# Query projection and rotary embedding two tiles at a time in a fused attention and feed-forward layer

## The chip, the cores and the metric

The kernel runs on all 8 cores of one Trainium2 chip. The time is the device time of the slowest core in microseconds (us), the median of several executions.

## The reference

One "sandwich" layer on x of shape 4 x 2048 x 2048 in float32: a causal attention with 32 query and 8 key/value heads of 64 columns, rotary embedding on queries and keys, then a feed-forward part with dequantised weights.

```python
def _layernorm(x, eps=1e-5): ...          # no scale, no shift
# attention
q = (x @ wq).reshape(b, s, 32, 64).transpose(0, 2, 1, 3)
k, v = ...                                # 8 heads each, repeated 4 times
q, k = _apply_rope(q, cos, sin), _apply_rope(k, cos, sin)
scores = einsum('bhqd,bhkd->bhqk', q, k) / 8, masked causally
out = einsum('bhqk,bhkd->bhqd', softmax(scores), v) @ wo
# feed-forward, weights int32 in 0..255
Wg = (gate_w - 128) * gate_scale[:, None] # Wu, Wd alike
h = silu(x @ Wg.T) * (x @ Wu.T);  out = h @ Wd.T
# layer
x = x + _layernorm(attention(_layernorm(x)))
x = x + _layernorm(feed_forward(_layernorm(x)))
```

`_apply_rope` takes the even and odd columns e, o of each head and gives e cos - o sin and e sin + o cos.

## The kernel before

Two cores share one of the four batches. Each computes keys and values for all 2048 rows and everything else for its own 1024 rows, which are eight tiles of 128 (two runs of 64 rows each). Five engine programs run beside each other and are kept in order by semaphores alone; each engine takes its instructions strictly in the order in which its program issues them. Everything lies in one hand-planned slab of SBUF and in eight PSUM banks.

Stages by time in the profiled execution: layer norm, key and value projection (to about 203 us), a prologue (to about 232 us), the attention (to about 620 us), output projection, the feed-forward part to the end.

The attention is a list of `NST` = 288 steps: 32 heads of 9 steps, in 8 groups of 4 heads that share one key/value head and one block of 256 columns of wq. A step (`STEPS`) is up to 1024 columns of scores, all pieces that fit two PSUM banks under the causal rule. For step i of the loop at L539

- TensorE computes `scores(i)` (L512) into banks 0/1 or 2/3, then `values(i - LAG)` (L532, LAG = 3) into banks 4 and 5 (chunk 0 and 1 of the own rows), then transposes (L481) and a quarter of a projection tile (L461);
- ScalarE computes exp of step i (`exps`, L752) and, in the step after a chunk of a head is complete, the logarithm and exponential that invert the denominator (`inv_den`, L760 and L764);
- VectorE, one iteration later, multiplies the diagonal pieces by the mask (`masks`, L967; every step of a head but the last has one or two), and multiplies a finished chunk by the inverse denominator (`att`, L975). `att` of chunk 1 of a head comes in iteration 3 of the next head, behind the mask of step 2; chunk 0 in iteration 6.

`values` of a step waits for the step's exp and masks, and where it begins a chunk (chunk 1 in step 2) for `att` of the previous head, which reads the same bank. `scores(i)` waits for exp of step i - 2.

The queries of group g are made beside the attention of group g - 1. `q_slot(g, p)` says at which step the projection of tile p begins (36 steps a group, shifted by `QOFF`); it takes four steps, and QSTART leaves one step in nine without projection. Four steps after its slot, VectorE rotates the tile (`q_rope`, L906): `rope` (L863) does four multiplies out of PSUM into four temporaries, a subtraction and an addition into `qrot`; then a square (L917) into `qsq`, which lies over `eye_f`, and a reduction (L919). After four tiles a product with the greatest key norm (L924) goes to ScalarE, which makes a bound from it (`bound`, L740), and VectorE writes it negated into the 65th column of `qrot` (`q_bound`, L931). Transposes (`q_trs`, at `tr_slot`) turn pairs of tiles, and VectorE copies them to `qT` (`q_ev`, L937).

For g = 0 tile p uses bank p % 4, later tiles banks 6 and 7 in turn; the transposes share 6 and 7 (`TRBANK`), and waits on `q_rd` (tile read out of PSUM) and `q_ev` (transposes copied) keep them apart. The prologue makes all of group 0 and the first 13 steps' share of group 1 before the first scores.

Of the kernel before, what the change touches and what calls it, by code (L numbers as in the profile page):

```python
# [13 lines left out]
OP = mybir.AluOpType  # L14
# [96 lines left out]
def build_nc():  # L111
# [27 lines left out]
    with ExitStack() as top:  # L139

        one = lambda n: top.enter_context(nc.semaphore(n))
        c.s = Sems(*[one(n) for n in SEMS],
                   *[[one(f"{n}{k}") for k in range(m)] for n, m in GROUPS])
        sb = lambda name, shape, dt: top.enter_context(nc.sbuf_tensor(name, shape, dt))

        END = 206976
        slab = sb("slab", [128, END // 2], BF16)

        def vb(off, cols, parts=128):
            return slab[0:parts, off // 2:off // 2 + cols]  # L150

        def vf(off, cols, parts=128):
            return slab[0:parts, off // 2:off // 2 + 2 * cols].bitcast(F32)


        c.kT = vb(0, 16384, 65)
        c.v = vb(32 * KB, 12288)
        c.wk = vb(56 * KB, 8192)
        c.wv = vb(72 * KB, 8192)
        c.xown_t = vb(88 * KB, 16384)  # L160
        c.xt = [vf((120 + 8 * i) * KB, 2048) for i in range(XS)]
        c.l1 = [vb((144 + 4 * i) * KB, 2048) for i in range(2)]
        c.attT = vb(120 * KB, 16384)
        c.wq = [vb((152 + 8 * i) * KB, 4096) for i in range(2)]
        c.fm = [vb((168 + 4 * i) * KB, 2048) for i in range(FS)]
        c.qT = [vb((168 + 8 * i) * KB, 4096, 65) for i in range(2)]
        c.p = [vb((184 + 2 * i) * KB, 1024) for i in range(PS)]
        c.kcos_s = vf(188 * KB, 512)
        c.ksin_s = vf(190 * KB, 512)
        c.kt4 = [vf((194 + i) * KB, 256) for i in range(4)]  # L170
        c.rden = vf(194 * KB, 1024)
        c.ones8 = vf(184 * KB, 128, 8)
        c.kdiag = vf(184 * KB + 512, 8, 8)
        c.kc = vf(184 * KB + 544, 1, 8)
        c.krot = [vb((198 + i) * KB, 512) for i in range(2)]
        c.ksq = vb(200 * KB, 512)
        c.qrot = vb(198 * KB, 264 * NP)

        c.wo = [vb((56 + 16 * i) * KB, 8192) for i in range(4)]
        c.ap = [vf((32 + 8 * i) * KB, 2048) for i in range(2)]  # L180
        c.xo = [vf(152 * KB, 2048), vf(48 * KB, 2048)]
        c.l3 = [vb((184 + 4 * i) * KB, 2048) for i in range(2)]

        c.ln3 = vb(0, 16384)
        c.hdn = vb(32 * KB, 65536)
        c.wg = [vb((160 + 8 * i) * KB, 2048) for i in range(WS)]
        c.wu = [vb((164 + 8 * i) * KB, 2048) for i in range(WS)]
        c.gs = [vb(192 * KB + KB * i, 512) for i in range(4)]
        c.wd = [vb((160 + 4 * i) * KB, 2048) for i in range(DS)]
        c.y = vb(0, 16384)  # L190
        c.dsc_b = vf(192 * KB, 2048)
        c.x2r = [vf((32 + 8 * i) * KB, 2048) for i in range(NP)]
        c.gsc_s = vf(200 * KB, 64)
        c.usc_s = vf(200 * KB + 256, 64)
        c.ystat = vf(200 * KB + 512, 8 * 24)

        c.pview = lambda i, first, dist, n: vb((184 + 2 * i) * KB + 2 * first, n * dist).rearrange(
            "p (a r) -> p a r", a=n)[:, :, 0:64]

        c.nmr = sb("nmr", [128, 2], F32)  # L200
        c.negm = sb("negm", [128, 2], F32)
        c.qt4 = sb("qt4", [128, 512], F32)
        c.qcos_s = sb("qcos_s", [128, 256], F32)
        c.qsin_s = sb("qsin_s", [128, 256], F32)
        c.eye_f = sb("eye_f", [128, 128], F32)

        c.qsq = c.eye_f[:].bitcast(BF16)
        c.eye_b = sb("eye_b", [128, 128], BF16)
        c.mask_s = sb("mask_s", [128, 64], BF16)
        c.stat6 = sb("stat6", [128, 24], F32)  # L210
        c.mv = sb("mv", [128, 4], F32)
        c.lnt = sb("lnt", [128, 2], F32)
        c.rstd = sb("rstd", [128, 2], F32)
        c.epsv = sb("epsv", [128, 1], F32)
        c.knm = sb("knm", [128, 8], F32)
        c.kn8 = sb("kn8", [128, 8], F32)
        c.kmaxb = sb("kmaxb", [128, 8], F32)
        c.q2 = sb("q2", [128, 16], F32)
        c.cg = sb("cg", [128, 16], F32)

        c.ps = [top.enter_context(nc.psum_tensor(n, [128, 1024], F32))
                for n in ("ps01", "ps23", "ps45", "ps67")]
        c.block = top.enter_context(nc.Block())

        @c.block.sync
        def _(e):
            sp_program(c, e)

        @c.block.gpsimd
        def _(e):  # L230
            pool_program(c, e)

        @c.block.tensor
        def _(e):
            pe_program(c, e)

        @c.block.scalar
        def _(e):
            act_program(c, e)

        @c.block.vector
        def _(e):
            dve_program(c, e)
# [5 lines left out]


def q_bank(g, p):
    return p % 4 if g == 0 else 6 + p % 2


def tr_bank(g, pp):
# [126 lines left out]
def pe_program(c, e):  # L382
# [60 lines left out]
    def q_mms(g, p, lo, hi):  # L443
        if lo == 0:
            e.wait_ge(s.wq_in[g % 2], 16 * (g // 2 + 1))
            if g == 0:
                e.wait_ge(s.xt_ev, NX)
                e.wait_ge(s.k_rd, NX)
                if p >= 4:
                    e.wait_ge(s.q_rd, p - 3)  # L450
            else:
                e.wait_ge(s.q_rd, g * NP + p - 1)

                if g == 1 and p == 0:
                    e.wait_ge(s.kt_ev, NX)
                if p == 7:
                    e.wait_ge(s.q_ev, g * 4 + 1)
                elif g > 1 and p in (0, 2, 3):
                    e.wait_ge(s.q_ev, (g - 1) * 4 + (2, 0, 3, 4)[p])
        for dm in range(lo, hi):  # L460
            ins = e.matmul(bank(c, q_bank(g, p))[:, 0:256],  # L461
                           c.xown_t[:, dm * 1024 + p * 128:dm * 1024 + (p + 1) * 128],
                           c.wq[g % 2][:, dm * 256:(dm + 1) * 256], start=(dm == 0), stop=(dm == 15))
        if hi == 16:
            ins.then_inc(s.q_mm, 1)

    def q_trs(g, pp):
        e.wait_ge(s.q_rot, g * 2 + pp // 2 + 1)
        if g == 0:
            e.wait_ge(s.v_ev, NX)  # L470
            if pp >= 2:
                e.wait_ge(s.q_ev, pp - 1)
        else:

            e.wait_ge(s.q_rd, min(g * NP + (6, 7, 9, 10)[pp], NG * NP))
            e.wait_ge(s.q_ev, g * 4 + pp)
        b = bank(c, tr_bank(g, pp), parts=65).bitcast(BF16)
        for pl in range(2):
# [19 lines left out]
    def scores(i):  # L498
# [5 lines left out]
            e.wait_ge(s.q_ev, g * 4 + 4)  # L504
        if i < 2:
            e.wait_ge(s.kt_ev, NX)
            e.wait_ge(s.q_rd, NP)
        else:
            e.wait_ge(s.exp_done, i - 1)
        for b in range(2):  # L510
# [28 lines left out]
    for i in range(-QOFF, NST + LAG):  # L539
        if 0 <= i < NST:  # L540
            scores(i)
        if i == -QOFF + 6:
            q_trs(0, 2)
            q_trs(0, 3)
        if i >= LAG:
# [287 lines left out]
def dve_program(c, e):  # L833
# [69 lines left out]
    k_rope(NX - 1)  # L903


    def q_rope(g, p):  # L906
        e.wait_ge(s.q_mm, g * NP + p + 1)
        if g >= 1:
            e.wait_ge(s.q_tr, (g - 1) * 4 + p // 2 + 1)
        dst = c.qrot[:, p * 264:(p + 1) * 264].rearrange("p (h r) -> p h r", h=4)[:, :, 0:64]  # L910
        own.inc(rope(bank(c, q_bank(g, p))[:, 0:256], 4, c.qcos_s[:, p * 32:(p + 1) * 32],
                     c.qsin_s[:, p * 32:(p + 1) * 32],
                     [c.qt4[:, 128 * k:128 * (k + 1)].rearrange("p (h j) -> p h j", h=4) for k in range(4)],
                     dst, (s.q_rd, g * NP + p + 1)))
        own.wait()
        sq = c.qsq.rearrange("p (h r) -> p h r", h=4)
        own.inc(e.tensor_tensor(out=sq, in0=dst, in1=dst, op=OP.mult))  # L917
        own.wait()
        own.inc(e.reduce_sum(out=c.q2[:, (p % 4) * 4:(p % 4) * 4 + 4], in_=sq, axis=AX))  # L919
        if p % 4 == 3:  # L920
            own.wait()
            if g * 2 + p // 4 >= 1:
                e.wait_ge(s.q_rot, g * 2 + p // 4)
            e.tensor_scalar(out=c.cg[:], in0=c.q2[:], scalar1=c.kmaxb[:, g:g + 1], scalar2=None,  # L924
                            op0=OP.mult).then_inc(s.q2_rdy, 1)

    def q_bound(g, hf):

# [18 lines left out]
    q_rope(0, 0)  # L947
    e.wait_ge(s.kn_b, 1)
    own.inc(e.tensor_copy(out=c.kmaxb[:], in_=bank(c, 7)[:, 0:8]))
    for p in range(1, 5):  # L950
        q_rope(0, p)
    q_bound(0, 0)
    for p in range(5, NP):
        q_rope(0, p)
    q_bound(0, 1)
    q_ev(0, 0)
    q_ev(0, 1)
# [21 lines left out]
    for i in range(-QOFF, NST + LAG + 1):  # L979
        if 1 <= i <= NST:  # L980
            masks(i - 1)
        for ch in range(2):
            h, st = divmod(i - 1 - LAG, 9)
            if i - 1 >= LAG and st == (2, 8)[ch]:
                att(h, ch)
        if i == -QOFF + 7:
            q_ev(0, 2)
            q_ev(0, 3)
        for g in range(1, NG):
# [4 lines left out]
                if i == q_slot(g, 4 * hf + 3) + BOUND + 1:  # L994
                    q_bound(g, hf)
            for p in range(NP):
                if i == q_slot(g, p) + 4:
                    q_rope(g, p)


    def aggr(k):
# [196 lines left out]
```

## Time and profile before

| | |
|---|---|
| median of 3 runs | 2095.2 us |
| fastest, slowest of them | 2094.61, 2379.88 us |
| the profiled execution | 2097.76 us |
| its span, slowest core | 2096.2 us |
| spans of the 8 cores | 2087.4 to 2096.2 us |
| TensorE busy | 1976.2 us |
| VectorE busy | 765.0 us |
| ScalarE busy | 575.4 us |

The span is the time from a core's first to its last instruction. Busy is the time in which an engine had at least one instruction in work; a matmul's record reaches beyond the time after which the next one may start, so that a busy TensorE is not TensorE at its peak. All views below are of the slowest core, and their times count from the start of its span. PE is TensorE (PEld its weight loads), DVE VectorE, ACT ScalarE. In the views by time, equal instructions that follow each other are one line, and a bracket gives the idle time before and what ended it.

### The profile page before, as it was taken

How to read it: one execution, taken by the hardware profiler on the slowest of the kernel's cores; microseconds unless marked ns; L12 is line 12 of the kernel's file. 1: busy time of each engine (PE TensorE's matmuls, PEld its weight loads, DVE VectorE, ACT ScalarE, POOL GpSimd, SP SyncE). 2: the span in 40 equal slices, each digit the busy share in tenths (PEclk: the TensorE clock that was granted, in tenths of full speed). 3: DMA queues.
4: the chain of work that ended last, by engine and by line, in shares of the span. 5: the costliest groups of instructions: out<-in, count | busy, mean ns of one | idle time of the engine just before them, and what ended most of it. 6: DMA issues, size and time to landing. Idle time of an engine off the chain costs nothing.

```text
span 2096.2 us, 28845 instructions; the slowest of 8 cores (2087.4 to 2096.2 us)
## 1 busy us (share of the span) xinstructions
PE 1976.2 (94%) x10500; PEld 975.9 (47%) x10500; DVE 765.0 (36%) x1737; ACT 575.4 (27%) x803; POOL 150.7 (7%) x218
## 2 busy tenths in 40 slices
PE   1799899999989999999999999999999999999977
PEld 0355666666534444444444444444444444444433
DVE  5686766666526832121211212112122102031215
ACT  1354498889982210101101010110101000000003
POOL 1000000000000011111111111011110000000000
PEclk9899999999999999999999999999999999999989
DMA  9330151110346455555455554555445645455475
GB/s 194 123 121 21 21 101 31 33 22 22 51 73 160 141 86 76 81 80 74 72 77 81 80 73 72 79 81 79 72 72 80 107 74 81 72 79 76 75 201 161
DMA packets 39800, 175.82 MB, mean 84 GB/s; under 512 B 4560, under 2 KB 4944, under 8 KB 32880
## 3 DMA queue, kind: packets, MB, share of 16 engines
q0 software_dynamic: 30592, 121.71, 38.5%
q1 hardware_dynamic: 9072, 52.25, 8.2%
q8 instruction: 90, 1.47, 0.3%
q14 instruction: 46, 0.38, 0.1%
HBM read 278.81 MB, written 16.78 MB: 141 GB/s over the span
## 4 chain that ended last, share of the span: by engine, by line
PE 84%; DVE 5%; ACT 4%; issue 3%; DMA 3%; DVEq 0%; SPq 0%; ACTq 0%; POOLq 0%
PE ps L633 21%; PE ps L610 21%; PE ps L600 21%; PE ps L570 5%; PE ps L512 3%; PE ps L532 3%; ACT slab L752 3%; PE ps L461 3%; PE ps L412 3%; PE ps L402 2%; DMA mask_s<-mask 1%; DMA slab<-xb 1%; DMA slab<-wd_p 1%; ACT ps L760 1%; DVE stat L850 1%
## 5 line engine op out<-in xcount | busy, mean ns | idle before, releaser
L600 PE MATMUL ps<-slab 128*128 128x512 bf16 x2048 | 462.9, 379 | 0.0
L610 PE MATMUL ps<-slab 128*128 128x512 bf16 x2048 | 462.9, 379 | 0.0
L633 PE MATMUL ps<-slab 128*128 128x512 bf16 x2048 | 444.3, 380 | 14.9 <-DVE slab L1011 14.9
L1066 DVE SCALAR_TENSOR_TENSOR slab<-ps,slab 128x512 bf16<-128x512 f32 x128 | 96.2, 752 | 699.5 <-PE ps L610 698.8
L633 PEld LDWEIGHTS ps<-slab 128*128 128x128 bf16 x2048 | 200.8, 98 | 258.2 <-issue 18.0
L610 PEld LDWEIGHTS ps<-slab 128*128 128x128 bf16 x2048 | 200.4, 98 | 241.3
L600 PEld LDWEIGHTS ps<-slab 128*128 128x128 bf16 x2048 | 200.3, 98 | 241.5
L808 ACT ACTIVATE slab<-ps,slab 128x512 bf16<-128x512 f32 x128 | 88.0, 687 | 782.8 <-PE ps L600 782.8
L752 ACT ACTIVATE slab<-ps 128x1024 bf16<-128x1024 f32 (+1 forms) x288 | 272.3, 975 | 34.1 <-PE ps L512 29.0
L1011 DVE TENSOR_SCALAR slab<-slab 128x2048 bf16<-128x2048 bf16 x192 | 126.1, 690 | 285.7 <-DMA slab<-wd_p 274.3
L512 PE MATMUL ps<-slab 65*128 65x512 bf16 (+7 forms) x768 | 166.1, 318 | 18.1 <-ACT slab L752 17.6
L532 PE MATMUL ps<-slab 128*128 128x512 bf16 (+7 forms) x768 | 165.4, 317 | 10.0 <-DVE slab L967 9.9
L687 ACT ACTIVATE lnt<-mv,epsv 128x1 f32<-128x1 f32 x40 | 11.9, 298 | 550.6 <-DVE negm L1111 439.9
L461 PE MATMUL ps<-slab 128*128 128x256 bf16 x1024 | 150.0, 276 | 3.7 <-DVE qt L872 3.0
L366 POOL DMA_DIRECT2D slab<-wg_p x61 | 61.2, 1003 | 847.1 <-PE ps L610 719.6
L461 PEld LDWEIGHTS ps<-slab 128*128 128x128 bf16 x1024 | 95.1, 98 | 40.0 <-issue 8.5
L570 PE MATMUL ps<-slab 128*128 128x512 bf16 x512 | 111.6, 379 | 0.0
L512 PEld LDWEIGHTS ps<-slab 65*128 65x128 bf16 x768 | 68.2, 98 | 62.6 <-issue 38.8
L532 PEld LDWEIGHTS ps<-slab 128*128 128x128 bf16 x768 | 64.9, 97 | 68.1 <-issue 22.1
L967 DVE TENSOR_TENSOR slab<-slab,mask_s 128x128 bf16<-128x128 bf16 (+1 forms) x320 | 58.9, 208 | 69.2 <-ACT slab L752 65.5
L570 PEld LDWEIGHTS ps<-slab 128*128 128x128 bf16 x512 | 49.8, 98 | 59.0 <-issue 0.3
L391 PE MATMUL ps<-eye_b,slab 128*128 128x128 bf16 x256 | 20.1, 242 | 57.8 <-DVE slab L860 54.8
(92 smaller groups left out, 1091.3 us busy)
## 6 DMA issues: line engine op xcount, KB each, us to landing
slab<-wg_p POOLq DMA_DIRECT2D x64, 512.0 KB, 7.3
slab<-wu_p POOLq DMA_DIRECT2D x64, 512.0 KB, 9.4
slab<-wd_p POOLq DMA_DIRECT2D x64, 512.0 KB, 6.2
slab<-xb SPq DMA_DIRECT2D x16, 1024.0 KB, 5.9
slab<-wq_p POOLq DMA_DIRECT2D x8, 1024.0 KB, 9.1
slab<-wo_p POOLq DMA_DIRECT2D x4, 2048.0 KB, 26.3
slab<-xown SPq DMA_DIRECT2D x8, 1024.0 KB, 9.5
x2scr<-slab SPq DMA_DIRECT2D x8, 1024.0 KB, 6.2
```

The lines of the kernel that those rows point to most:

```text
L412: ins = e.matmul(bank(c, 4 + t % 2), c.fm[t % FS][:, dm * 128:(dm + 1) * 128], c.wv[:, dm * 512:(dm + 1) * 512], start=(dm == 0), stop=(dm ...
L461: ins = e.matmul(bank(c, q_bank(g, p))[:, 0:256], c.xown_t[:, dm * 1024 + p * 128:dm * 1024 + (p + 1) * 128], c.wq[g % 2][:, dm * 256:(dm ...
L512: ins = e.matmul(bank(c, 2 * (i % 2) + b)[:, off:off + n], c.kT[:, g * 2048 + cc * 128:g * 2048 + (cc + 1) * 128], c.qT[g % 2][:, (h % 4) ...
L532: ins = e.matmul(bank(c, 4 + ch)[:, q0 - ch * 512:q0 - ch * 512 + n], c.v[:, vcol:vcol + 128], c.p[i % PS][:, b * 512 + off:b * 512 + off ...
L570: return e.matmul(bank(c, (p * 4 + j) % 6), c.attT[:, dm * 1024 + p * 128:dm * 1024 + (p + 1) * 128], c.wo[j][:, dm * 512:(dm + 1) * 512], ...
L600: ins = e.matmul(bank(c, hf * 4 + ib % 2), c.wg[ib % WS][:, dm * 128:(dm + 1) * 128], c.ln3[:, dm * 1024 + hf * 512:dm * 1024 + (hf + 1) * ...
L610: ins = e.matmul(bank(c, hf * 4 + 2 + ib % 2), c.wu[ib % WS][:, dm * 128:(dm + 1) * 128], c.ln3[:, dm * 1024 + hf * 512:dm * 1024 + (hf + ...
L633: return e.matmul(bank(c, DBANK[tt]), c.hdn[:, ic * 1024 + tt * 128:ic * 1024 + (tt + 1) * 128], c.wd[(hq * 16 + ic // 4) % DS][:, (ic % 4 ...
L752: e.activation(out=c.p[i % PS][:, c0:c1], in_=bank(c, 2 * (i % 2), 2)[:, c0:c1], func=ACT.Exp, bias=0.0, scale=1.0).then_inc(s.exp_done, 1)
L808: e.activation(out=c.gs[u % 4][:], in_=bank(c, hf * 4 + ib % 2), func=ACT.Silu, bias=0.0, scale=c.gsc_s[:, ib:ib + 1]).then_inc(s.silu_don ...
L1011: return e.tensor_scalar(out=w[:], in0=w[:], scalar1=-128.0, scalar2=None, op0=OP.add)
L1066: e.scalar_tensor_tensor(out=c.hdn[:, ib * 1024 + hf * 512:ib * 1024 + (hf + 1) * 512], in0=bank(c, hf * 4 + 2 + ib % 2), scalar=c.usc_s[: ...
```

## The change

- Bank: two tiles 2j and 2j + 1 go to the two halves of one bank (`q_bank`), group 0 to banks 0 to 3, later groups to 6 and 7 in turn. `q_rd` now counts pairs, and waits of `q_mms` and `q_trs` are restated for them; only the even tile of a pair waits.
- Rotation: `q_rope(g, j)` rotates both tiles with one set of operations on 128x256 elements, with views of four dimensions. Two temporaries are used twice instead of four once, so that an own wait stands between the subtraction and the second pair of multiplies. The square goes to `qt4`, square and reduction cover both tiles. The product with the key norm is a function of its own, `q_norm`.
- Steps: `QOFF` 13 becomes 15, `TRSLOT` and `TRBANK` change, `BOUND` 8 becomes 9. A pair is rotated at the odd tile's old place, four steps after its slot. In the prologue the second half's transposes of group 0 come at the ninth step instead of the seventh.

```diff
-QOFF = 13
+QOFF = 15
-TRSLOT = [29, 34, 43, 47]
-TRBANK = [7, 6, 6, 7]
-BOUND = 8
+TRSLOT = [24, 31, 42, 49]
+TRBANK = [7, 6, 7, 6]
+BOUND = 9
 def q_bank(g, p):
-    return p % 4 if g == 0 else 6 + p % 2
+    return p // 2 if g == 0 else 6 + (p // 2) % 2
 # q_mms
-                if p >= 4:
-                    e.wait_ge(s.q_rd, p - 3)
-            else:
-                e.wait_ge(s.q_rd, g * NP + p - 1)
+            elif p % 2 == 0:
+                e.wait_ge(s.q_rd, g * 4 + p // 2 - 1)
                 if g == 1 and p == 0:
                     e.wait_ge(s.kt_ev, NX)
-                if p == 7:
+                if p == 6:
                     e.wait_ge(s.q_ev, g * 4 + 1)
-                elif g > 1 and p in (0, 2, 3):
-                    e.wait_ge(s.q_ev, (g - 1) * 4 + (2, 0, 3, 4)[p])
+                elif g > 1:
+                    e.wait_ge(s.q_ev, (g - 1) * 4 + 2 + p // 2)
-            ins = e.matmul(bank(c, q_bank(g, p))[:, 0:256],
+            ins = e.matmul(bank(c, q_bank(g, p))[:, (p % 2) * 256:(p % 2 + 1) * 256],
 # q_trs
-            e.wait_ge(s.q_rd, min(g * NP + (6, 7, 9, 10)[pp], NG * NP))
+            e.wait_ge(s.q_rd, min(g * 4 + 2 + pp, NG * 4))
 # the loop of TensorE (VectorE's q_ev alike, 7 -> 9)
-        if i == -QOFF + 6:
+        if i == -QOFF + 8:
             q_trs(0, 2)
             q_trs(0, 3)
 # VectorE
-    def q_rope(g, p):
-        ...
+    def q_rope(g, j):
+        e.wait_ge(s.q_mm, g * NP + 2 * j + 2)
+        if g >= 1:
+            e.wait_ge(s.q_tr, (g - 1) * 4 + j + 1)
+        ...
+        own.wait()
+        e.tensor_tensor(out=tmp[0], in0=sv[:, :, :, :, 0], in1=cb, op=OP.mult)
+        own.inc(e.tensor_tensor(out=tmp[1], in0=sv[:, :, :, :, 1], in1=sb, op=OP.mult))
+        own.wait()
+        own.inc(e.tensor_tensor(out=dst[:, :, :, 0:32], in0=tmp[0], in1=tmp[1], op=OP.subtract))
+        own.wait()
+        e.tensor_tensor(out=tmp[0], in0=sv[:, :, :, :, 0], in1=sb, op=OP.mult)
+        e.tensor_tensor(out=tmp[1], in0=sv[:, :, :, :, 1], in1=cb, op=OP.mult).then_inc(s.q_rd, 1)
+        e.wait_ge(s.q_rd, g * 4 + j + 1)
+        own.inc(e.tensor_tensor(out=dst[:, :, :, 32:64], in0=tmp[0], in1=tmp[1], op=OP.add))
+        own.wait()
+        ...
+        own.inc(e.tensor_tensor(out=sq, in0=rows, in1=rows, op=OP.mult))
+        own.wait()
+        own.inc(e.reduce_sum(out=c.q2[:, (j % 2) * 8:(j % 2) * 8 + 8], in_=sq, axis=AX))
 # the loop of VectorE
-                if i == q_slot(g, p) + 4:
-                    q_rope(g, p)
+                if p % 2 and i == q_slot(g, p) + 4:
+                    q_rope(g, p // 2)
+                    if p % 4 == 3:
+                        q_norm(g, p // 4)
```

## Rows read from the trace of the kernel before

**Rows 1.** The page: the span, and TensorE's busy tenths in 40 equal slices.

```profile
span 2096.2 us, 28845 instructions; the slowest of 8 cores (2087.4 to 2096.2 us)
...
PE   1799899999989999999999999999999999999977
```

**Rows 2.** Stretches: length; PE, PEld, DVE, ACT, POOL busy (xcount); clock, DMA.

```profile
283.80:528.90 245.10, 234.59 (x1762) 151.09 (x1761) 161.22 (x602) 219.23 (x280) 2.12 (x4) 1.00 0.17 33
576.40:619.70 43.30, 32.97 (x188) 14.50 (x187) 13.13 (x48) 41.07 (x52) 0.00 (x0) 1.00 0.35 62
```

**Rows 3.** The same, ScalarE exp (L752) alone: head 0, then 1 to 26.

```profile
232.30:246.90 14.60, 8.54 (x9) 0.88 0.01 1
247.00:565.20 318.20, 222.05 (x234) 1.00 0.20 37
```

**Rows 4.** Who waited for whom, 260 to 620 us: total, times, longest.

```profile
PE ps L532 <- DVE slab L967: 8.4, 20, 1.4
```

**Rows 5.** One head, VectorE: start, us, line, operation, operands, count.

```profile
395.84 0.82 DVE L967 TENSOR_TENSOR slab<-slab,mask_s 128x128 bf16<-128x128 bf16 x4
...
398.39 0.69 DVE L975 TENSOR_TENSOR slab<-ps,slab 64x512 bf16<-64x512 f32 x1 [1.02 <-ACT slab L764]
...
400.03 0.29 DVE L869 TENSOR_TENSOR qt<-ps,qcos_s 128x128 f32<-128x128 f32 x1 [0.40 <-issue]
...
402.01 0.42 DVE L919 TENSOR_REDUCE q<-eye_f 128x4 f32<-128x256 bf16 x1
402.35 0.35 DVE L967 TENSOR_TENSOR slab<-slab,mask_s 128x128 bf16<-128x128 bf16 x2
```

**Rows 6.** ScalarE by time in the same head.

```profile
398.31 2.94 ACT L752 ACTIVATE slab<-ps 128x1024 bf16<-128x1024 f32 x3
401.15 0.58 ACT L760 ACTIVATE ps<-ps 64x512 f32<-64x512 f32 x1
...
402.48 1.73 ACT L752 ACTIVATE slab<-ps 128x1024 bf16<-128x1024 f32 x2
```

**Rows 7.** TensorE by time in the same head.

```profile
393.11 0.60 PE L512 MATMUL ps<-slab 65*128 65x512 bf16 x3
...
399.48 0.59 PE L512 MATMUL ps<-slab 65*128 65x512 bf16 x3 [0.32 <-ACT slab L752]
399.91 0.49 PE L532 MATMUL ps<-slab 128*128 128x256 bf16 x2
400.24 0.60 PE L461 MATMUL ps<-slab 128*128 128x256 bf16 x4
...
401.98 0.49 PE L512 MATMUL ps<-slab 65*128 65x256 bf16 x2
402.71 0.59 PE L532 MATMUL ps<-slab 128*128 128x512 bf16 x3 [0.24 <-DVE slab L967]
```

**Rows 8.** VectorE by time, rotation of one key tile (L869 to L887).

```profile
199.29 0.41 DVE L872 TENSOR_TENSOR slab<-ps,slab 128x256 f32<-128x256 f32 x1
199.81 0.43 DVE L874 TENSOR_TENSOR slab<-slab 128x256 bf16<-128x256 f32 x1
200.15 0.42 DVE L875 TENSOR_TENSOR slab<-slab 128x256 bf16<-128x256 f32 x1
200.67 0.42 DVE L885 TENSOR_TENSOR slab<-slab 128x512 bf16<-128x512 bf16 x1
201.20 0.69 DVE L887 TENSOR_REDUCE kn<-slab 128x8 f32<-128x512 bf16 x1
```

**Rows 9.** All engines by time, end of the prologue.

```profile
222.07 5.28 PE L461 MATMUL ps<-slab 128*128 128x256 bf16 x24 [2.33 <-DVE qt L872]
...
226.02 0.23 DVE L924 TENSOR_SCALAR cg<-q,kmaxb 128x16 f32<-128x16 f32 x1 [0.18 <-DVE q L919]
...
227.07 0.20 DVE L931 TENSOR_SCALAR slab<-cg 128x16 bf16<-128x16 f32 x1 [0.81 <-ACT cg L745]
...
231.67 0.57 PE L512 MATMUL ps<-slab 65*128 65x512 bf16 x2
```

More of the change, by code:

```diff
@@ L205, in build_nc @@
         c.eye_f = sb("eye_f", [128, 128], F32)
-        c.qsq = c.eye_f[:].bitcast(BF16)
         c.eye_b = sb("eye_b", [128, 128], BF16)
@@ L448, in q_mms @@
                 e.wait_ge(s.k_rd, NX)
-                if p >= 4:
-                    e.wait_ge(s.q_rd, p - 3)
-            else:
-                e.wait_ge(s.q_rd, g * NP + p - 1)
+            elif p % 2 == 0:
+                e.wait_ge(s.q_rd, g * 4 + p // 2 - 1)
                 if g == 1 and p == 0:
                     e.wait_ge(s.kt_ev, NX)
-                if p == 7:
+                if p == 6:
                     e.wait_ge(s.q_ev, g * 4 + 1)
-                elif g > 1 and p in (0, 2, 3):
-                    e.wait_ge(s.q_ev, (g - 1) * 4 + (2, 0, 3, 4)[p])
+                elif g > 1:
+                    e.wait_ge(s.q_ev, (g - 1) * 4 + 2 + p // 2)
         for dm in range(lo, hi):
-            ins = e.matmul(bank(c, q_bank(g, p))[:, 0:256],
+            ins = e.matmul(bank(c, q_bank(g, p))[:, (p % 2) * 256:(p % 2 + 1) * 256],
                            c.xown_t[:, dm * 1024 + p * 128:dm * 1024 + (p + 1) * 128],
-                           c.wq[g % 2][:, dm * 256:(dm + 1) * 256], start=(dm == 0), stop=(dm == 15))
+                           c.wq[g % 2][:, dm * 256:(dm + 1) * 256], start=(dm == 0), stop=(dm == 15),
+                           skip_group_check=True)
         if hi == 16:
@@ L506, in scores @@
             e.wait_ge(s.kt_ev, NX)
-            e.wait_ge(s.q_rd, NP)
+            e.wait_ge(s.q_rd, 4)
         else:
@@ L903, in dve_program @@
     k_rope(NX - 1)
-    def q_rope(g, p):
-        e.wait_ge(s.q_mm, g * NP + p + 1)
+    def q_rope(g, j):
+        e.wait_ge(s.q_mm, g * NP + 2 * j + 2)
         if g >= 1:
[L909 to L914, printed above, removed]
+            e.wait_ge(s.q_tr, (g - 1) * 4 + j + 1)
+        sv = bank(c, q_bank(g, 2 * j)).rearrange("p (t h j two) -> p t h j two", t=2, h=4, two=2)
+        dst = c.qrot[:, j * 528:(j + 1) * 528].rearrange("p (t h r) -> p t h r", t=2, h=4)
+        tab = lambda x: x[:, j * 64:(j + 1) * 64].rearrange("p (t j) -> p t j", t=2)[:, :, None, :].broadcast_to(
+            (128, 2, 4, 32))
+        cb, sb = tab(c.qcos_s), tab(c.qsin_s)
+        tmp = [c.qt4[:, 256 * k:256 * (k + 1)].rearrange("p (t h j) -> p t h j", t=2, h=4) for k in range(2)]
@@ L915, in q_rope @@
         own.wait()
-        sq = c.qsq.rearrange("p (h r) -> p h r", h=4)
-        own.inc(e.tensor_tensor(out=sq, in0=dst, in1=dst, op=OP.mult))
+        e.tensor_tensor(out=tmp[0], in0=sv[:, :, :, :, 0], in1=cb, op=OP.mult)
+        own.inc(e.tensor_tensor(out=tmp[1], in0=sv[:, :, :, :, 1], in1=sb, op=OP.mult))
         own.wait()
[L919 to L925, printed above, removed]
+        own.inc(e.tensor_tensor(out=dst[:, :, :, 0:32], in0=tmp[0], in1=tmp[1], op=OP.subtract))
@@ new lines, in q_rope @@
+        own.wait()
[4 more added lines that the diff above has]
+        own.wait()
+        rows = c.qrot[:, j * 528:(j + 1) * 528].rearrange("p (a r) -> p a r", a=8)[:, :, 0:64]
+        sq = c.qt4[:, 0:256].bitcast(BF16).rearrange("p (a r) -> p a r", a=8)
@@ L927, in q_bound, with q_norm @@
+        own.inc(e.tensor_tensor(out=sq, in0=rows, in1=rows, op=OP.mult))
+        own.wait()
+        own.inc(e.reduce_sum(out=c.q2[:, (j % 2) * 8:(j % 2) * 8 + 8], in_=sq, axis=AX))
+    def q_norm(g, hf):
+        own.wait()
+        if g * 2 + hf >= 1:
+            e.wait_ge(s.q_rot, g * 2 + hf)
+        e.tensor_scalar(out=c.cg[:], in0=c.q2[:], scalar1=c.kmaxb[:, g:g + 1], scalar2=None,
+                        op0=OP.mult).then_inc(s.q2_rdy, 1)
     def q_bound(g, hf):
@@ L949, in dve_program @@
     own.inc(e.tensor_copy(out=c.kmaxb[:], in_=bank(c, 7)[:, 0:8]))
-    for p in range(1, 5):
-        q_rope(0, p)
+    q_rope(0, 1)
+    q_norm(0, 0)
+    q_rope(0, 2)
     q_bound(0, 0)
-    for p in range(5, NP):
-        q_rope(0, p)
+    q_rope(0, 3)
+    q_norm(0, 1)
     q_bound(0, 1)
@@ L985, in dve_program @@
                 att(h, ch)
-        if i == -QOFF + 7:
+        if i == -QOFF + 9:
             q_ev(0, 2)
```

## Prediction

> **What bounds the kernel now.** I read the page first, then the stretches of the attention stage, then who waited for whom, then one head instruction by instruction. On the page [rows 1] TensorE is busy in nine tenths of nearly every slice. The edit touches only slices 4 to 12, some 200 to 620 us, where the query projection and the attention run; all behind them depends on this stage only through its end. So the question is how much longer or shorter this stage gets.
>
> In groups 1 to 5 (283.8 to 528.9 us, 180 steps) TensorE is busy 234.6 of 245.1 us and ScalarE 219.2; in the last group, which has no projection left, they are busy 33.0 and 41.1 of 43.3 [rows 2]. A head takes nine steps; the 234 steps of heads 1 to 26 fill 318.2 us, 12.24 us a head, and head 0 takes 14.6 us at a mean granted clock of 0.88 [rows 3]. VectorE is busy two thirds of the time. It is no bound by its sum, yet TensorE waited for it 20 times, 8.4 us in total, always values (L532) for a mask (L967) [rows 4]. That is the point: what counts is when VectorE is free, not how long it works.
>
> One head shows why; its scores of step 0 start at 393.11 [rows 7]. In VectorE's program a rotation stands between the masks. Here one tile's rotation starts at 400.03, behind the mask of step 3, its last instruction (the reduction) starts at 402.01, and the masks of steps 4 and 5 follow at 402.35 [rows 5]. The values that need this mask start at 402.71 instead of 402.31, which is 401.98 plus the 0.33 us that a group of the same 768 columns takes (399.91 to 400.24) [rows 7]. So a block of 2.3 us costs 0.4 us of TensorE's time there.
>
> **The change part by part.**
>
> *Rotation, two tiles at once (L906 to L925).* Six operations on 128x256 float32 take the place of twelve on 128x128, one square of 128x512 the place of two of 128x256, and one reduction the place of two. Key rotation in the trace works on exactly these sizes [rows 8]: 0.34 us from one operation to the next (L874 to L875), 0.52 where a semaphore stands between (L872 to L874), 0.52 from the last addition to the square, 0.53 to the reduction, which takes 0.69, of which the follower overlaps 0.08 (mask at 402.35, reduction over at 402.43 [rows 5]). The new program has two multiplies, a wait, the subtraction, a wait, two multiplies, a wait, the addition, a wait, the square, a wait, the reduction: 0.34 + 0.52 + 0.52 + 0.34 + 0.52 + 0.52 + 0.53 + 0.61 = 3.9 us until the next instruction. Bounds: nothing can be less than the 2.3 us of one tile [rows 5]; twice that, 4.6 us, is the upper end, should the four-dimensional views run slower than the key's three-dimensional ones. I take 3.9, since the key rotation has the same element counts. Two tiles cost 0.7 us less than now, but in one piece.
>
> *Where the block lands.* With QOFF 15 an odd tile's rotation comes at steps 8-15, 17-15, 26-15 and 35-15 of a group, all of them iteration 2 of a head (counted modulo nine). Before, rotations stood at iterations 0 and 4. In VectorE's queue the block now stands behind the masks of step 1 and ahead of the mask of step 2, the product that ends the previous head (L975, chunk 1), and the masks of steps 3 and 4. Step 2's values (issued in step 5) need both the mask and that product: their second half writes the accumulator that the product reads. In the head shown the masks of step 1 end at 396.66 [rows 5]. Block to 400.6; mask 0.2; product 0.69, to 401.5; another 0.14 until TensorE starts (the first of the two masks from 402.35 is over near 402.57, its values start at 402.71 [rows 5, 7]): 401.63. Today these values start at 399.91 and their second matmul at 400.02 [rows 7]. TensorE waits 1.6 us. The block can't start sooner, as exp of step 1, and with it the mask, hangs on scores of the same head. In every second head the norm product (q_norm: it waits 0.18 us for the reduction and takes 0.23) lies ahead of the mask too, which adds 0.4 us there [rows 9].
>
> *Is the wait covered?* TensorE issues in order, and behind these values stand the projection of step 5 and scores of step 6, so nothing runs. Later in the head ScalarE has 1.0 us less of slack: its logarithm of chunk 0 (401.15 [rows 6]) needs these values; it moves to about 402.15, and the start of exp of step 6 from 402.48 to 403.5, its end to 404.5. Scores of step 8, which need it, come at about 404.8 by TensorE's own work (401.63 and 7,400 columns between, at 0.11 us per 256: 3.2 us), so ScalarE adds nothing, but only just.
>
> *What goes.* The mask of step 4 is ready long before its values now, so today's 20 waits vanish: 8.4 us of idle time, plus 0.16 each for the tail of the matmul before that counts as busy (0.40 by the starts, 0.24 by the idle time in the head shown), 11.6 us [rows 4, 7].
>
> *Transposes and projection at other steps.* Same instructions, same number per group; they read qrot and banks whose readers are done. The projection's empty step moves from step 4 to step 2. Scores of step 5 waited 0.32 us for exp of step 3, which ends behind ScalarE's logarithm and exp of the denominator; that hangs on exp of step 2, not on the projection, and stays [rows 6, 7]. The projection of the last group ends two steps sooner: that head is rid of 8 matmuls, 0.9 us, of which I count 0.6, as ScalarE comes next there. DMA: weights of the next group are released by the same count of tiles, two steps sooner, which nothing waits for. No cost.
>
> *Prologue.* Eight tiles are rotated at 2.5 us each now; four pairs at 3.9 + 0.2 (a wait of its own behind each) are 16.4 against 20.2. The first waits for a second tile, at most 16 x 0.11 = 1.8 us; I take 1.2, as VectorE still has the key norm to finish. So q_bound of the second half, 227.07 now [rows 9], comes 2.6 us sooner. TensorE gets 8 more projection matmuls there (8 x 0.11 = 0.9 us, 256 columns each, by the 0.33 us of 768 [rows 7]), but no longer waits 2.33 us for a read bank at 222.07; scores start near 229.1 instead of 231.67 [rows 9]. Bounds 0 and 3.8; I take 2.6. Head 0 has no previous head to end and took 14.6 at half clock for a part; I give it 1 us.
>
> *Sum.* 26 heads x 1.6 = 41.6; 13 x 0.4 = 5.2; minus 11.6, 2.6, 1.0 and 0.6: +31 us. The profiled execution took 2097.8 us (span 2096.2), so about 2129; the median of the runs is 2.6 us below it, so 2126 us.
>
> *A rule on it.* By the rows of the key rotation two tiles together cost 3.9 us against 4.6 [rows 5, 8]. The Trainium skill (Perfetto Trace Analysis, Optimizing Scalar/DVE operations) says that larger operations help where the engine is saturated, and that where Vector is not saturated but causes bubbles elsewhere, smaller instructions may finish sooner. VectorE at 161 of 245 us [rows 2] is the second case; by this half of the rule the change goes the wrong way, by the first half it would save 0.7 us a pair.
>
> **The rivals.**
>
> *Not slower: the block is short enough or falls into slack.* The values of step 2 would not wait if the block took under 2.3 us (from 396.66 to 400.02, less 0.2, 0.69 and 0.14) [rows 5, 7], and the change breaks even near 2.7, where 31 us over 26 heads, 1.2 each, have gone. Without any wait 11.6 + 2.6 + 1.0 + 0.6 us would be gained: 2079 us. For it: VectorE does less work in all, and today's mask waits do go. Against: one tile alone takes 2.3, and the key rotation's sizes leave no room [rows 8]. Chance 0.14.
>
> *Slower still: the clock.* TensorE stands still 1.6 to 2 us in each head. In head 0, which follows the waits of the prologue, its clock was granted at 0.88 in the mean [rows 3]: 3.5 of 14.6 us at 1.2 GHz instead of 2.4, which costs 1.75 us of work. If every second head got the same, it would be 13 x 1.75 = 23 us more: 2149. Against: in the last group TensorE is busy only 33.0 of 43.3 us at a clock of 1.00 [rows 2], which is less than about 11.5 of 13.5 after the change. The Trainium skill (TensorE: Matmul & The Clock Gate, A second HAM failure mode: psum-queue depth-cycling) describes short idles between matmul groups that make the clock swing; by the last group this trace does not agree. Chance 0.1.
>
> *Slower views.* The block at 4.6 instead of 3.9 adds 0.7 x 26 = 18 us: 2144. Chance 0.1.
>
> **How the numbers follow.** The forecast, a block of 3.5 to 4.2 us, has 0.66 and its own range is 2108 to 2138. Together with part of the slower cases the range goes to 2145; down to 2092 it takes in all blocks that cost the head more than they give back, and leaves out only the case without any wait. About 2 % (42 us) is what a measurement of this kernel can tell from no change. Over 2137 lie the two slower rivals and the forecast's upper edge, together 0.2; faster by over 2 % would be more than all of TensorE's waits in the stage give back: 0.01; the rest, 0.79, is within 2 %.
>
> **What would show it.** In the profile after: waits of L532 for the product L975 of about 1.5 us or more in each of heads 1 to 26, and none for the mask of step 4; a pair's rotation of 3.9 us from its first multiply to the next mask; heads of 13.4 to 13.9 us; scores starting near 229 us; granted clock 1.00 from 250 us on. Wrong if values of step 2 start without a wait, if heads stay near 12.2, or if the clock dips behind them.

## The result and the profile after

The changed kernel takes 2137.7 us in the median (2136.2 to 2166.5, 5 runs) against 2095.2; the ratio is 1.0201, 95% interval 1.0183 to 1.0219. It is 42.5 us slower where 31 were forecast. In some executions of every kernel here the cores of one die, or of both, show a lower granted clock and take several per cent longer; the ratios leave these out. The profiled execution took 2136.2 us, 38.4 more than that of before.

The page of the kernel after, answering to [rows 1]:

```profile
span 2134.7 us, 28433 instructions; the slowest of 8 cores (2126.6 to 2134.7 us)
...
PE   1799888888889999999999999999999999999977
```

TensorE lost a tenth in the attention slices, and VectorE's busy time fell from 765.0 to 740.0 us: less work, more time. The stretches, with the columns of [rows 2], heads 1 to 26; and, with the columns of [rows 3], head 0 and two short stretches:

```profile
239.20:604.20 365.00, 319.71 (x2264) 200.74 (x2263) 187.91 (x572) 286.98 (x365) 5.82 (x11) 0.96 0.20 34
```

```profile
226.90:239.10 12.20, 8.02 (x9) 1.00 0.01 2
...
404.40:407.80 3.40, 0.88 (x1) 0.50 0.02 5
373.60:380.40 6.80, 2.04 (x3) 0.50 0.36 66
```

Heads 1 to 26 fill 365 us instead of 318.2, and the granted clock over them is 0.96 instead of 1.00: it falls to 1.2 GHz in six stretches, of which two are shown. Head 0 takes 12.2 us instead of 14.6, now at a clock of 1.00. Who waited for whom, 240 to 640 us (line, total, times, longest), answering to [rows 4]:

```profile
PE ps L530 <- DVE slab L981: 23.6, 26, 1.5
PE ps L510 <- ACT slab L750: 18.4, 34, 1.5
PE ps L530 <- DVE slab L989: 10.8, 26, 0.6
```

L530 is values, L510 scores, L981 the masks, L989 the product that ends a head. Both waits of values are there 26 times, once in each of heads 1 to 26. One head of the same kind as that of [rows 5] and [rows 7], VectorE first:

```profile
414.18 0.36 DVE L981 TENSOR_TENSOR slab<-slab,mask_s 128x128 bf16<-128x128 bf16 x2 [0.71 <-ACT slab L750]
414.46 0.42 DVE L916 TENSOR_TENSOR qt<-ps,qcos_s 128x256 f32<-128x256 f32 x1
414.80 0.41 DVE L917 TENSOR_TENSOR qt<-ps,qsin_s 128x256 f32<-128x256 f32 x1
415.32 0.42 DVE L919 TENSOR_TENSOR slab<-qt 128x256 bf16<-128x256 f32 x1
415.85 0.42 DVE L921 TENSOR_TENSOR qt<-ps,qsin_s 128x256 f32<-128x256 f32 x1
416.19 0.41 DVE L922 TENSOR_TENSOR qt<-ps,qcos_s 128x256 f32<-128x256 f32 x1
416.71 0.42 DVE L924 TENSOR_TENSOR slab<-qt 128x256 bf16<-128x256 f32 x1
417.23 0.42 DVE L928 TENSOR_TENSOR qt<-slab 128x512 bf16<-128x512 bf16 x1
417.76 0.69 DVE L930 TENSOR_REDUCE q<-qt 128x8 f32<-128x512 bf16 x1
418.37 0.18 DVE L981 TENSOR_TENSOR slab<-slab,mask_s 128x64 bf16<-128x64 bf16 x1
418.58 0.69 DVE L989 TENSOR_TENSOR slab<-ps,slab 64x512 bf16<-64x512 f32 x1
```

```profile
410.54 0.60 PE L510 MATMUL ps<-slab 65*128 65x512 bf16 x3
...
417.36 0.59 PE L510 MATMUL ps<-slab 65*128 65x512 bf16 x3 [0.32 <-ACT slab L750]
418.69 0.27 PE L530 MATMUL ps<-slab 128*128 128x256 bf16 x1 [0.74 <-DVE slab L981]
419.42 0.38 PE L530 MATMUL ps<-slab 128*128 128x512 bf16 x1 [0.46 <-DVE slab L989]
...
424.33 0.60 PE L510 MATMUL ps<-slab 65*128 65x512 bf16 x3
```

The block runs from 414.46 to the mask at 418.37: 3.91 us, behind the mask of step 1. The values of step 2 could have had their second matmul 0.54 us after the scores at 417.36 (0.43 and 0.11), at 417.90; it starts at 419.42. That is a wait of 1.5 us, in two pieces, as the first matmul needs only the mask and the second the product. The head lasts 424.33 - 410.54 = 13.8 us, within the forecast of 13.4 to 13.9. It is one of the heads that hold the transposes and no norm product; those with the norm product take 13.3 us where the clock doesn't fall, just below that forecast, though they wait longer.

Where the clock falls, the same matmuls take longer. In the head before, which has the norm product as well (TensorE by time):

```profile
403.56 0.27 PE L530 MATMUL ps<-slab 128*128 128x256 bf16 x1 [1.02 <-DVE slab L981]
404.48 0.58 PE L530 MATMUL ps<-slab 128*128 128x512 bf16 x1 [0.65 <-DVE slab L989]
404.86 1.06 PE L458 MATMUL ps<-slab 128*128 128x256 bf16 x4
405.71 1.06 PE L510 MATMUL ps<-slab 65*128 65x512 bf16 x3
```

Four projection matmuls fill 0.85 us (404.86 to 405.71), elsewhere 0.43. This head took 15.1 us against the 13.3 of its kind.

The account, by the starts of the matmuls in the two traces: heads 1 to 26 at full clock +33.8 us, the falls of the clock in them +13.4 (the sum of what six heads, 2, 4, 10, 12, 24 and 26, took above others of their kind), head 0 -2.3, from the first projection matmul to the first scores -2.4 (29.0 to 26.6 us). The stage before, in which nothing was edited, ended 2.4 us sooner on this core, and what lies behind head 26 took 1.6 us less: +38.5, the difference of the spans. The other cores of the profiled execution tell the same: heads 1 to 26 took 362 to 366 us with five or six falls of the clock, against 318 to 319 before.

### The profile page after: what moved, and what is told of

Read it like the earlier page. It is cut to its first block, busy times and chain, and to the rows that moved or that the text cites. A ratio compares the mean times of both kernels' runs of the same rounds, so it can differ in the third digit from the quotient of the medians.

```text
span 2134.7 us, 28433 instructions; the slowest of 8 cores (2126.6 to 2134.7 us)
## 1 busy us (share of the span) xinstructions
PE 1987.8 (93%) x10500; PEld 981.2 (46%) x10500; DVE 740.0 (35%) x1481; ACT 577.7 (27%) x803; POOL 151.0 (7%) x218
## 4 chain that ended last, share of the span: by engine, by line
PE 86%; DVE 6%; ACT 3%; DMA 3%; issue 2%; DVEq 0%; SPq 0%; ACTq 0%; POOLq 0%
PE ps L631 21%; PE ps L608 21%; PE ps L598 20%; PE ps L568 5%; PE ps L510 4%; PE ps L530 4%; PE ps L458 4%; PE ps L411 3%; ACT slab L750 2%; PE ps L401 2%; DMA mask_s<-mask 1%; DVE slab L989 1%; DMA slab<-xb 1%; DMA slab<-wd_p 1%; PE ps L479 1%
## 5 line engine op out<-in xcount | busy, mean ns | idle before, releaser
L631 PE MATMUL ps<-slab 128*128 128x512 bf16 x2048 | 444.0, 380 | 14.8 <-DVE slab L1027 14.8
L530 PE MATMUL ps<-slab 128*128 128x512 bf16 (+7 forms) x768 | 175.8, 326 | 36.3 <-DVE slab L981 25.3
L510 PE MATMUL ps<-slab 65*128 65x512 bf16 (+7 forms) x768 | 170.4, 324 | 24.0 <-ACT slab L750 23.4
L530 PEld LDWEIGHTS ps<-slab 128*128 128x128 bf16 x768 | 69.0, 99 | 101.1 <-issue 57.6
L981 DVE TENSOR_TENSOR slab<-slab,mask_s 128x128 bf16<-128x128 bf16 (+1 forms) x320 | 57.3, 208 | 148.4 <-ACT slab L750 147.3
L510 PEld LDWEIGHTS ps<-slab 65*128 65x128 bf16 x768 | 69.9, 99 | 75.3 <-issue 52.3
```

The lines of the kernel that those rows point to most:

```text
L510: ins = e.matmul(bank(c, 2 * (i % 2) + b)[:, off:off + n], c.kT[:, g * 2048 + cc * 128:g * 2048 + (cc + 1) * 128], c.qT[g % 2][:, (h % 4) ...
L530: ins = e.matmul(bank(c, 4 + ch)[:, q0 - ch * 512:q0 - ch * 512 + n], c.v[:, vcol:vcol + 128], c.p[i % PS][:, b * 512 + off:b * 512 + off ...
L631: return e.matmul(bank(c, DBANK[tt]), c.hdn[:, ic * 1024 + tt * 128:ic * 1024 + (tt + 1) * 128], c.wd[(hq * 16 + ic // 4) % DS][:, (ic % 4 ...
```

## The experiments

All are timed against runs of the kernel before on the same chip. Theory: a rotation in one piece stands ahead of VectorE work that values need soon, and its length beyond the slack is lost to each head. Rivals: the shared bank or the pair's operations cost it; the moved steps cost it; the clock costs most of it.

**The length of the block.** First shorter: square, reduction and norm product two iterations later, behind the mask of step 3.

```diff
                     q_rope(g, p // 2)      # now ends with the addition
-                    if p % 4 == 3:
-                        q_norm(g, p // 4)
+                if p % 2 and i == q_slot(g, p) + 6:
+                    q_square(g, p // 2)    # square and reduction
+                    if p % 4 == 3:
+                        q_norm(g, p // 4)
```

> The changed kernel with the square, the reduction and the norm product of a pair moved two iterations later, behind the mask of step 3; the rotation stays in iteration 2. The block ahead of the mask of step 2 is then 2.7 us instead of 3.9 or 4.3. Theory: the wait of the values of step 2 falls from 1.7 or 2.1 to 0.4 us, 1.2 to 1.6 us a head off, and with it the falls of the clock: 2096 us; 2107 if the clock falls as often as in the changed kernel. Rival (the length of the block does not decide): no less than 2130.

Measured: 2090.8 us, ratio 0.998 (0.9969 to 0.999), 47 us less than the changed kernel by an edit that removes no instruction. Waits of TensorE, 240 to 640 us:

```profile
PE ps L510 <- ACT slab L750: 26.4, 47, 1.5
PE ps L530 <- DVE slab L995: 0.8, 2, 0.4
```

The 34.4 us of waiting for VectorE are 0.8. Pairing, shared bank and all moved steps are as in the changed kernel, so none of them costs what it lost. The result is 5 us better than the sum said.

Then longer, with the square done twice:

```diff
-        own.inc(e.tensor_tensor(out=sq, in0=rows, in1=rows, op=OP.mult))
-        own.wait()
+        for _ in range(2):
+            own.inc(e.tensor_tensor(out=sq, in0=rows, in1=rows, op=OP.mult))
+            own.wait()
```

> The changed kernel with the square of each pair done twice, which makes the block ahead of the mask of step 2 0.53 us longer and changes nothing else. Theory (each us of the block is a us of every head): 26 x 0.53 = 14 us more than the changed kernel, 2151 us, and more if the clock falls more often. Rival (the wait is set by something else, as ScalarE's chain): 2138 to 2142 us.

Measured: ratio 1.0516 (1.0413 to 1.062); spans of 2187 to 2230 us on the eight cores, at mean clocks of 0.94 to 0.96. Heads without a fall of the clock took 13.8 us where those of the changed kernel take 13.3, and 14.3 where they take 13.8: the 0.53 us. But on the slowest core most heads took 16.7 to 17.4, because the clock fell in nearly every one. That core, columns as in [rows 2], in a stage that lies all but its end ahead of the query projection, and in the attention:

```profile
80.60:232.00 151.40, 151.40 (x820) 74.16 (x818) 92.76 (x197) 60.73 (x90) 0.00 (x0) 0.81 0.17 57
...
245.00:600.00 355.00, 307.92 (x1898) 186.63 (x1896) 168.20 (x503) 232.26 (x294) 3.70 (x7) 0.83 0.17 29
```

By the ratios it is 66 us slower than the changed kernel (1.0516 less 1.0201, of 2095), some 20 us either way by the intervals, and not 14. Not all of it is the edit's: on the slowest core and one other the first row's clock of 0.81 belongs to work that the edit doesn't touch, and their first matmul of the query projection started at 224 us, against 199 to 202 on the other six. Heads 1 to 26 took 413 to 431 us on the eight cores, 420 in the mean, where the changed kernel took 364: 56 us more. The 14 are there as waits, the clock adds some 42. The number given for this run missed for that reason.

**The norm product.** It moves behind the mask of step 2 and the product of the previous head:

```diff
-                    if p % 4 == 3:
-                        q_norm(g, p // 4)
+                if p % 4 == 3 and i == q_slot(g, p) + 5:
+                    q_norm(g, p // 4)
```

> The changed kernel with the norm product of every second pair one iteration later, behind the mask of step 2 and the product of the previous head. In the changed kernel the heads without the norm wait 1.7 us for VectorE and those with it 2.1, and every head in which TensorE's clock fell is one with it or follows one. Theory A (the falls come from the longer waits): 13 x 0.4 = 5 us of waits and about 12 us of falls go, 2120 us, no fall in heads 1 to 26. Theory B (the falls come of themselves or from any wait of 1.7 us): 2132 us, falls as before.

Measured: ratio 1.0123 (0.9982 to 1.0263), a wide interval that does not tell it from either kernel; the fastest run took 2127.4 us, the spans of its cores 2118.4 to 2125.9. Its waits, 240 to 640 us:

```profile
PE ps L530 <- DVE slab L981: 18.4, 26, 1.1
PE ps L530 <- DVE slab L989: 10.9, 26, 0.5
```

The 5.2 us of the 13 norm products are gone (23.6 to 18.4), and heads with it take 12.9 instead of 13.3. The falls are not: six or seven in heads 1 to 26 on every core, five or six in the changed kernel. Most cost 1.5 to 1.7 us here, where some of the changed kernel cost up to 3.1, and they come also in heads without the norm product, behind waits of 1.5 us. Theory A is out in its strong form; that the truth lies between A and B is a reading of one execution.

**TensorE's order.** In step 5 of each head the projection goes ahead of the waiting values:

```diff
-        if i >= LAG:
+        if i >= LAG and i % 9 != 5:
             values(i - LAG)
         ...                                # transposes, projection
+        if i >= LAG and i % 9 == 5:
+            values(i - LAG)
```

> The changed kernel, but in step 5 of each head TensorE issues the four projection matmuls ahead of the waiting values instead of behind them. Nothing of VectorE's work moves. Theory (TensorE loses the wait because it issues in order): 0.43 us of each wait of 1.7 or 2.1 us is filled, 26 x 0.43 = 11 us, and some falls of the clock go too: 2120 us (2112 to 2128). Rival (the loss is VectorE's and ScalarE's chain, and TensorE's order doesn't matter): 2135 to 2140 us.

Measured: 2124.4 us, ratio 1.0138 (1.0123 to 1.0154). The waits, 240 to 640 us:

```profile
PE ps L530 <- DVE slab L983: 12.6, 26, 1.1
PE ps L530 <- DVE slab L991: 11.1, 26, 0.6
```

Nothing of VectorE moved, and the wait for the mask fell from 23.6 to 12.6 us. So the wait costs because TensorE issues nothing behind it until it ends, as forecast.

**The place.** The changed kernel with QOFF 13 (the block in iteration 4) and 18 (iteration 8):

```diff
-QOFF = 15
+QOFF = 13     # pair_q13;  18 in pair_q18
```

> The changed kernel with QOFF 13, the old steps: pairs rotated in iteration 4, between the masks of steps 3 and 4. Theory (the size of the block where the old kernel had one): the values of step 4 wait about 1.6 us instead of 0.4 in each head, 2.0 with the norm, heads near 13.3 us, 2118 us without falls of the clock and 2130 with some. Rival (the moved steps are what costs, pairing is free or a gain): 2085 us, heads near 12.

> The changed kernel with QOFF 18 instead of 15 and nothing else: a pair is then rotated in iteration 8 of a head, behind the mask of step 7; step 8 has no mask, and the next mask is needed only by the values issued in step 3 of the next head, about 5 us later. Theory (the cost is the place of a 3.9 us block ahead of the mask of step 2 and the product of the previous head): no wait of values for VectorE, heads of 11.4 to 11.9 us instead of 13.3 to 13.8, no fall of the clock behind 250 us, 2075 us (2068 to 2085), faster than both kernels. Rival (sharing a bank or the pair's own operations cost it, wherever they stand): near 2137, at best 2125.

Measured: QOFF 13 gives 1.0248 (1.0203 to 1.0293), lowest 2140.7 us; the values of step 4 wait for their mask 26 times, 46.6 us in all on the slowest core, 2.0 us a head by the starts in a core with few falls of the clock, where 1.6 to 2.0 were expected; in time it is 10 us above what was said. QOFF 18 gives 2094.8 us, ratio 1.0 (0.9989 to 1.001). The two tell that the place decides, and pairing is no loss in itself. But 2075 was a miss. Its waits, then VectorE and TensorE around the end of one head:

```profile
PE ps L510 <- ACT slab L750: 18.6, 26, 1.5
PE ps L530 <- DVE slab L981: 11.9, 26, 1.4
```

```profile
389.57 0.18 DVE L981 TENSOR_TENSOR slab<-slab,mask_s 128x64 bf16<-128x64 bf16 x1
389.66 0.41 DVE L916 TENSOR_TENSOR qt<-ps,qcos_s 128x256 f32<-128x256 f32 x1
...
392.95 0.69 DVE L930 TENSOR_REDUCE q<-qt 128x8 f32<-128x512 bf16 x1
393.56 0.69 DVE L981 TENSOR_TENSOR slab<-slab,mask_s 128x128 bf16<-128x128 bf16 x5
```

```profile
389.61 0.60 PE L510 MATMUL ps<-slab 65*128 65x512 bf16 x3
...
394.13 0.59 PE L530 MATMUL ps<-slab 128*128 128x512 bf16 x3 [0.21 <-DVE slab L981]
```

The next head's scores start at 389.61, so that the block begins when the head does, not 1 us before it. I had taken the mask of step 7 at its time in the kernel before; here it comes 1 us later, since exp of step 7 ends 0.8 us later in this schedule and a copy of transposes lies ahead of the mask. Masks of steps 0 to 2 then follow together (five at 393.56), and the values of step 0, due at 393.75, start at 394.13. By the starts of the matmuls in heads 1 to 26 such waits are 16 us, scores of step 8 lose another 10 to exp of step 6, and heads take 12.3 us where 11.4 to 11.9 were said; head 0 takes 14.8 instead of 12.2.

**Steps without pairing.** The kernel before with QOFF 15, and with 18:

```diff
-QOFF = 13
+QOFF = 15     # single_q15;  18 in single_q18
```

> The kernel before with QOFF 15 and nothing else: single tiles, rotated in iterations 2 and 7. Theory: a block of 2.4 us in iteration 2 makes the values of step 2 wait only 0.2 to 0.3 us, the one in iteration 7 makes nobody wait, heads near 11.9 us, 2086 us. Rival (the shift of the steps costs): 2110 us or more.

> The kernel before with QOFF 18 and nothing else: single tiles rotated in iterations 4 and 8. It tells what the pairing itself is worth at good steps. Theory (pairing saves VectorE time that nobody waits for; only place and length of the blocks count): the wait of 0.4 us of the values of step 4 stays, 2095 us (2088 to 2102), 5 to 15 us slower than the paired kernel with both remedies. Rival (the steps alone bring it): 2083 us.

Measured: 2115.2 us (1.0098, 1.0079 to 1.0118) and 2099.2 us (1.0019, 1.0009 to 1.0028). The first missed by 29 us. Its waits, 240 to 640 us, and ScalarE by time at step 6 of one head:

```profile
PE ps L512 <- ACT slab L752: 31.6, 50, 1.9
PE ps L461 <- DVE slab L937: 9.8, 13, 1.2
PE ps L532 <- DVE slab L975: 2.8, 11, 0.5
```

```profile
395.99 0.59 ACT L764 ACTIVATE slab<-ps 64x512 f32<-64x512 f32 x1
396.60 0.31 ACT L743 ACTIVATE cg<-cg,epsv 128x16 f32<-128x16 f32 x1
397.00 0.22 ACT L745 ACTIVATE cg<-cg 128x16 f32<-128x16 f32 x1
397.14 1.73 ACT L752 ACTIVATE slab<-ps 128x1024 bf16<-128x1024 f32 x2
```

The rotation cost what was said (5.6 us by the starts in heads 1 to 26, 0.2 a head). The rest is read from this trace, and no run parts its pieces; it came from the steps that QOFF carries along: the two operations of the bound (L743, L745) now stand between the inversion of the denominator and exp of step 6, on ScalarE's longest chain, a projection waits for transposes that VectorE copies too late, and no transposes fill the wait of scores for exp of step 3 any more. By the starts, against the kernel before, these are 9, 12 and 7 us. The changed kernel moved BOUND and TRSLOT too, and so met only the last of the three. The second came within its range, but not by its mechanism: the wait of step 4's values went (0.5 us of waits for masks are left), and 4.4 us of projection waiting for VectorE's copies and more waits for exp (23.6 us) took its place. Against the paired kernel with both remedies, below, it is 15 us slower.

**Both remedies.** Square later and QOFF 18 together, measured twice:

> Both remedies: square, reduction and norm two iterations later, and QOFF 18. The rotation (2.7 us) stands behind the mask of step 7, the square and reduction behind the mask of step 0. With QOFF 18 alone the values of step 0 waited 0.4 to 0.8 us for their mask, as the mask of step 7 came late. Theory (only blocks ahead of urgent masks cost): no wait for VectorE, heads of 11.8 to 12.0 us, 2082 us (2076 to 2088). Rival (ScalarE's own chain of exp, logarithm and exp now sets the head, and takes what VectorE gives back): heads of 12.2, 2092 us.

> The kernel with both remedies again, for an interval: in the first look its undisturbed cores spanned 2076 to 2082 us, heads took 11.8 to 12.1 us and no values waited for VectorE. Theory: 2083 us, 0.5 to 0.7 % below the kernel before, which no kernel with a wait for VectorE in each head reaches. Rival (ScalarE takes back what is won): 2090 or more.

The first time is inconclusive: lowest 2108.3 us, no ratio, though six cores of that execution spanned 2075.7 to 2082.2. The second: 2083.8 us (2082.9 to 2084.6), ratio 0.9945 (0.9933 to 0.9958), faster than both kernels. Waits of TensorE, 240 to 640 us:

```profile
PE ps L510 <- ACT slab L750: 22.1, 38, 1.5
PE ps L530 <- DVE slab L987: 0.5, 1, 0.5
```

Waits for VectorE are 0.5 us in all, and what remains are waits for exp: ScalarE's chain is next, which no run here tests.

**QOFF 17.** Once with the transposes as they are, once with two slots later (24 to 25, 42 to 43):

> The same with QOFF 17: the rotation in iteration 0, behind the projection of step 8 and ahead of the mask of step 0, which its values need 4 us later; square and reduction in iteration 2, behind the mask of step 1. Theory (both places have slack): no wait for VectorE worth naming, within 5 us of QOFF 18, 2084 us. Rival (iteration 2 is the critical place for any block, as the product of the previous head follows it): values of step 2 wait, 2095 us or more.

> The kernel with QOFF 17 and the square later, with the transposes of slots 24 and 42 one step later (25 and 43). In the run before it, no values waited for VectorE, but 13 transposes waited 18.7 us for the bound that q_bound writes one iteration ahead, behind the product of chunk 0 (L985 on), and every second head took 13.0 us instead of 11.5. Theory (that place of the transposes alone kept QOFF 17 behind QOFF 18): these waits go, 13 x 1.35 = 17 us, heads of 11.4 to 11.7 us, 2079 us, faster than all others. Rival (ScalarE's chain is the floor near 11.9 us a head): 2084 us. Rival 2 (the transposes wait as long one step later): 2095 us.

Measured: 2095.7 us (1.0003, 0.9994 to 1.0013) and 2089.2 us (0.9965, 0.9952 to 0.9978). The waits of the first, then of the second:

```profile
PE ps L479 <- DVE slab L946: 18.7, 13, 1.6
PE ps L510 <- ACT slab L750: 15.0, 18, 1.5
```

```profile
PE ps L510 <- ACT slab L750: 26.0, 29, 1.5
```

Neither theory nor rival of the first had its cause: transposes (L479) waiting for `q_bound` (L946). The second shows it: with the transposes one step later these waits are gone, but only 6.6 of 17 us come back, as waits for exp grow from 15.0 to 26.0. The first rival's mechanism, ScalarE's chain, took the rest by these waits, and QOFF 18 stays the better.

## Why the prediction held, and where it missed

- *The block of 3.9 us*: 3.91, each gap to 0.01 us as the key rotation's [rows 8]. Four-dimensional views cost nothing extra here.
- *Its place and the wait, 1.6 us and 2.0 with the norm*: 1.5 in the head shown, 37.4 us by the starts in heads 3 to 24, which is 44.2 for 26 against 46.8 forecast. Shown by making the block shorter and longer, by moving it, and by the order on TensorE. The Trainium skill's rule (Perfetto Trace Analysis, Optimizing Scalar/DVE operations), to break up instructions where an unsaturated Vector causes bubbles, agrees: the split block is the one that brought the time back.
- *What goes, 11.6 us*: the waits of step 4's values are gone; they were 9.6 us by the starts in heads 3 to 24, so 11.4 for 26.
- *"That ... stays" of the wait of scores of step 5, and moved steps at no cost*: a term mis-sized. Before, transposes stood in step 3 of half of the heads and filled this wait: it came to 6.9 us in heads 3 to 24. After, it is 11.8, some 6 us more for 26 heads. Small waits of projection and of step 8 that went gave 4 us back, so that the sum of the heads, +34.6, met +33.8 by two errors against each other.
- *Prologue 2.6 us*: 2.4. *Head 0, 1 us*: 2.3 on the slowest core, where before a part of it ran at half clock [rows 3] and now none does; on six of the other cores head 0 took 12.9 us before, and now 12.2 on five of these, 0.7 less.
- *The clock at 1.00 behind 250 us*: this is the step that failed. I gave it a chance of 0.1, arguing from the last group, where TensorE is busy 33.0 of 43.3 us at full clock [rows 2]. After the change it is busy 319.7 of 365.0 at 0.96, more busy by its sum and yet granted less. The argument was weak already before the result: its row is of the slowest core alone, and in the same trace of the kernel before each of the other seven cores has a clock of 0.96 over these 43.3 us. The row of core 2 stands below; TensorE was busier there than on the slowest. The Trainium skill's note (TensorE: Matmul & The Clock Gate, A second HAM failure mode: psum-queue depth-cycling), that short idles between matmul groups can make the clock swing, fits this: the trace shows it in six heads, and square_twice in nearly all of its slowest core.

The row of core 2 of the kernel before, columns as in [rows 2]:

```profile
576.40:619.70 43.30, 33.76 (x180) 15.19 (x181) 12.02 (x43) 38.61 (x49) 3.15 (x6) 0.96 0.27 43
```

The rival of the clock put falls into every second head and said 2149; they came in six heads of 26 and cost 13.4 us. The missing 11.5 us are these 13.4, less some 6 that the heads, head 0, the stage that nobody edited and what lies behind head 26 took less than forecast, plus 4 by which the medians lie further apart than the two profiled executions. So the total came nearer than the mechanism did, in part by luck.

"Within 2 %", with a chance of 0.79, ended on the edge, at 1.0201; the range of 2092 to 2145 holds the time. What stays open: what about a wait decides whether the clock falls. Head by head the same wait does and doesn't bring a fall. With QOFF 13 waits of 2.0 us a head brought one or two falls in heads 1 to 26 on seven cores, and ten on the eighth; on those seven the clock was 1.00 over 245 to 590 us, though TensorE was busy only 292 to 295 of these 345 us, a smaller share than in the changed kernel.

## What to carry to other kernels

In an engine that works in order, count the time from the start of a block to the next instruction that somebody waits for, not the engine's load: merging operations saved VectorE 25 us of work and cost the kernel 42, and splitting the merged block at its natural seam (rotation here, square and reduction two iterations later) gave back all and 4 us more. When a schedule is shifted, follow every instruction that the shift carries, small ones on the other engines above all, and take the chain's times from the new schedule, not from the old trace. A wait of TensorE that repeats can have a second price, the clock, which its length alone didn't foretell here.

## What was not expected of the hardware

0.53 us more on VectorE in each head, for waits of 1.8 to 2.5 us by the starts instead of 1.3 to 1.9, took the mean granted clock over 355 us of attention to 0.83 on the slowest core and 0.84 to 0.88 on the others, from 0.95 to 0.97, and made 56 us in heads 1 to 26 of the expected 14. Between no waits for VectorE (2091 us, clock 1.00 over 310 us of attention) and these there was no steady slope: the first 34 us of waits cost 47 us, the next 14 cost 56. And with QOFF 13, in another place of the head, waits of 2.0 us left the clock at 1.00 over 345 us of attention on seven of eight cores.
